# The first pass of a graph kernel: weighted sums with the targets' one-hot stationary and the rows streaming

## The chip, the cores and the metric

The kernel runs on one core of a Trainium2 chip. The metric is the time of one execution on the device, in microseconds; the median of several executions is compared. Engine names are those of the profile: PE is TensorE (PEld its weight loads, PEq and PEldq its sequencer, which hands the instructions on), DVE VectorE, ACT ScalarE, POOL GpSimd, SP SyncE.

## What is computed

Four graph layers follow one another on 3125 nodes of 128 features and 100000 edges. The pass of this document does the first, a graph convolution with a weight that is divided by its spectral norm:

```python
h = jnp.maximum(_layernorm(x, axis=-1), 0.0)
x = x + _L0_gnn_ref(h, edge_index, edge_weight, ...)

# in _L0_gnn_ref
w = jax.nn.sigmoid(edge_wt)
deg = jax.ops.segment_sum(w_a, col_a, num_segments=N)     # with one loop of weight 1 a node
dinv = jnp.where(deg > 0, deg ** (-0.5), 0.0)
norm = dinv[row_a] * w_a * dinv[col_a]
xw = x @ W_sn
msgs = norm[:, None] * xw[row_a]
out = jax.ops.segment_sum(msgs, col_a, num_segments=N) + bias
```

So each edge takes its source's row of `xw`, scaled by the edge's weight, and adds it to its target's row.

## The kernel before

`program` runs its stages one after the other. `prepare` and `sort_edges` sort the edges into 325 cells: a cell is one tile of 128 source nodes (NT = 25 tiles) and one window of 256 target nodes (W = 256, NW = 13 windows). The sorted list has T = 1120 chunks of 128 edges, and every chunk lies in one cell. `chunk_tables` makes, for each chunk, the tile of its sources and the first column of its window, and the node rows `nodes` (`xw` scaled by `dinv`), also split into three bf16 parts that sum to them. `pass_zero`, called "first pass" here, then forms the sums of the first layer, `relation_tables` and `pass_one` (the "second pass") those of the second layer, and `layer2`, `gcn` and `gat` the rest.

In `pass_zero` the unit of work is a batch of 8 chunks (G = 8), and a batch has two quads of 4 (QUAD = 4). Per quad:

- `gather` on PE (line 934): for each chunk three bf16 matmuls, one per part, with the one-hot of the edges' sources stationary and 128 columns of the node table streaming. They sum in the PSUM tile `r_ps` (one bank, 4 x 128 columns) and give each edge its source's row. The place in the table comes from the plan.
- ACT copies `r_ps` into `rows[:, q % 2]` (line 838), and this lets PE go on with the next gather (`rows_out`), as there is one `r_ps`.
- `scatter` on PE (line 943): for each chunk one fp32 matmul with the edges' rows stationary and the weighted one-hot of the targets `od` (256 columns) streaming. The 128 edges are summed over, and the result, features on the partitions and targets in the columns, is added into `sums`, 3200 columns of PSUM over seven banks, at the window's column, which comes from the plan.

DVE makes the one-hots: `oh_src` (line 861) once a batch, `od` (line 866) once a chunk, in two buffers; between them it builds the relation weights `wrel` for the second pass. ACT also stages the edges' fields (line 829). SP loads the source numbers.

PE's order is written out by hand: `gather` of quad q + 1 stands ahead of `scatter` of quad q. In the middle of each batch, between `scatter(i, 2 * b, ...)` and `gather(i, 2 * b + 2, ...)`, `plan_of` (line 921) loads the 16 numbers of the next batch from SBUF into PE's registers. A loop runs over SPAN = 20 batches at a time; of its T // (SPAN * G) = 7 turns the last is written out with constant counts, and one more plan load starts each turn. With NB = 4 buffers the other engines loop over 4 batches at a time.

At the end the sums stand transposed. ACT copies them from PSUM into `sumsT` (the tile `hT`, line 851), bank by bank, and PE turns the 25 tiles back into `sums` with a transpose each (line 973). Then `turned` lets DVE go on (line 908): the sums and the own row times `dinv`, bias, `x`, and the layer norm for the next layer.

In `pass_one` lines 1208 and 1216 do products of a shape like the one that the change introduces: a fp32 half of a one-hot, 128 columns, stationary, and 128 columns streaming, with addresses from registers. A fp32 matmul of the program shows in the trace as two weight loads and two matmuls.

Of the kernel before, what the change touches and what calls it, by code (L numbers as in the profile page):

```python
# [9 lines left out]
ACT = mybir.ActivationFunctionType  # L10
AX = mybir.AxisListType

P = 128
N = 3125
F = 128
# [3 lines left out]
NT = -(-N // P)  # L19
TAIL = N - (NT - 1) * P  # L20
W = 2 * P
# [31 lines left out]
def linker(eng, sem, count):  # L53

    def link(ins):
        count[0] += 1
        ins.then_inc(sem, 1)
        eng.wait_ge(sem, count[0])
        return count[0]
    return link  # L60


def bcast(ap, shape):
    return ap.broadcast_to(shape)
# [19 lines left out]
def root_of_variance(nc, act, var_ready, std_ready, st, nth=1):  # L84
    act.wait_ge(var_ready, nth)
    nc.scalar.activation(st[:, 1, :], st[:, 1, :], ACT.Sqrt).then_inc(std_ready, 1)
# [437 lines left out]
TB = 4  # L524
NTB = -(-NT // TB)
# [239 lines left out]
def pass_zero(nc, A, M, D, sem):  # L765

    with ExitStack() as ctx:
        sb, ps = spaces(nc, ctx, "p0")
        s = lambda name: sem(f"p0_{name}")
        NB = 4  # L770
        QUAD = G // 2
        QUADS = 2 * NB
        SPAN = 20
        assert T % (SPAN * G) == 0
        LOOPS = T // (NB * G)
        LEAD = 3
# [4 lines left out]
        od = sb("one_dst", [P, 2, G, W], F32)  # L781
        rows = sb("rows", [P, 2, QUAD, F], F32)
# [3 lines left out]
        comp, wacc = sb("comp", [P, B], F32), sb("wacc", [P, F], F32)  # L786
        assert (NT - 1) * F == (NW - 1) * W
        parts = M["parts"][:, :, :, :].rearrange("p k t f -> p (k t f)")
        sumsT = M["hT"][:, :, :].rearrange("p t f -> p (t f)")
        xc, sq = M["hT"], M["nodes"]  # L790
        sums = ps("sums", [P, 3584], F32)
        r_ps = ps("r_ps", [P, QUAD, F], F32)
# [2 lines left out]
        gathered, rows_out, summed = s("gathered"), s("rows_out"), s("summed")  # L795
        src_in = [s(f"src_in{b}") for b in range(NB)]
        comp_clear, weights_in, wrel_step = s("comp_clear"), s("weights_in"), s("wrel_step")
        sums_out, turned = s("sums_out"), s("turned")
        block = ctx.enter_context(nc.Block())

        @block.sync
# [24 lines left out]
        @block.scalar  # L826
        def _(act):
            def stage_batch(i, b):
                nc.scalar.activation(stage[:, b % NB, :, :], M["sorted"][:, bass.ds(i * (NB * G) + b * G, G), :],
                                     ACT.Copy).then_inc(stage_ready, 1)  # L830

            def body(i, last):
                for b in range(NB):
                    for h in range(2):
                        q = 2 * b + h
                        act.wait_ge(gathered, i * QUADS + (q + 1 + LEAD))
                        act.wait_ge(summed, i * QUADS + (q - 1 + LEAD))
                        nc.scalar.activation(rows[:, q % 2, :, :], r_ps[:, :, :], ACT.Copy).then_inc(rows_out, 1)
                    if not last:
                        act.wait_ge(dst_ready, i * QUADS + (2 * b + 2))  # L840
                        stage_batch(i, b + NB)

            for b in range(NB):
                stage_batch(0, b)
            with act.Fori(0, LOOPS - 1) as i:
                body(i, False)
            body(LOOPS - 1, True)
            act.wait_ge(summed, LOOPS * QUADS + LEAD)
            for n in range(NTB):
                end = min(512 * n + 512, NT * F)  # L850
                nc.scalar.activation(sumsT[:, 512 * n:end], sums[:, 512 * n:end], ACT.Copy).then_inc(sums_out, 1)
            root_of_variance(nc, act, M["var_ready"], M["std_ready"], M["stats"], 2)

        @block.vector
        def _(v):
            link = linker(v, M["linked"], M["links"])

            def one_hot_sources(i, b):
                v.wait_ge(src_in[b], i * 16 + 16)
                v.wait_ge(gathered, i * QUADS + (2 * b - 2 + LEAD))  # L860
                nc.vector.tensor_scalar(oh_src[:, b % 2, :], srcs[:, b, :], iota_p[:, 0:1], None,
                                        ALU.is_equal).then_inc(src_ready, 1)

            def weighted_targets(b, h):
                for k in range(QUAD * h, QUAD * h + QUAD):
                    ins = nc.vector.tensor_scalar(od[:, b % 2, k, :], M["iota_f"][:, :], stage[:, b, k, D_LOC:D_LOC + 1],  # L866
                                                  stage[:, b, k, W_SIG:W_SIG + 1], ALU.is_equal, ALU.mult)
                ins.then_inc(dst_ready, 1)

            def relation_weights(i, step):  # L870

                v.wait_ge(wrel_step, i * (1 + B) + (step + 1))
                if step == 0:
                    ins = nc.vector.tensor_copy(comp[:, :], wcomp[:, bass.ds(i * B, B)])
                elif step == 1:
                    ins = nc.vector.tensor_scalar(wacc[:, :], wbase[:, 0, :], comp[:, 0:1], None, ALU.mult)
                elif step < B:
                    ins = nc.vector.scalar_tensor_tensor(wacc[:, :], wbase[:, step - 1, :], comp[:, step - 1:step], wacc[:, :],
                                                         ALU.mult, ALU.add)
                else:  # L880
                    ins = nc.vector.scalar_tensor_tensor(M["wrel"][:, bass.ds(i, 1), :], wbase[:, B - 1:B, :], comp[:, B - 1:B],
                                                         wacc[:, :].unsqueeze(1), ALU.mult, ALU.add)
                ins.then_inc(wrel_step, 1)

            def body(i, last):
                for b in range(NB):
                    one_hot_sources(i, b)
                    v.wait_ge(stage_ready, i * NB + (b + 1))
                    v.wait_ge(summed, i * QUADS + (2 * b - 2 + LEAD))
                    for h in range(2):  # L890
                        weighted_targets(b, h)
                        if not last:
                            relation_weights(i, 2 * b + h)
                if not last:
                    relation_weights(i, B)

            v.wait_ge(iota_done, 1)
            link(nc.vector.tensor_copy(iota_p[:, :], iota_i[:, :]))
            nc.vector.memset(wcomp[:, :], 0.0).then_inc(comp_clear, 1)
            v.sem_inc(wrel_step, 1)  # L900
            v.wait_ge(weights_in, 32)
            with v.Fori(0, LOOPS - 1) as i:
                body(i, False)
            body(LOOPS - 1, True)
            v.wait_ge(turned, 1)
            agg = sums[:, 0:NT * F].rearrange("p (t f) -> p t f", f=F)
            full = [P, NT, F]
            x, h = M["x"][:, :, :], M["h"][:, :, :]
            bias = bcast(M["vec"][:, B0, :].unsqueeze(1), full)
            link(nc.vector.tensor_tensor(xc[:, :, :], agg, M["nodes"][:, :, :], ALU.add))  # L910
            link(nc.vector.tensor_tensor(xc[:, :, :], xc[:, :, :], bcast(M["dinv"][:, :].unsqueeze(2), full), ALU.mult))
            link(nc.vector.tensor_tensor(xc[:, :, :], xc[:, :, :], bias, ALU.add))
            link(nc.vector.tensor_tensor(x, xc[:, :, :], x, ALU.add))
            layer_norm(nc, v, link, M["var_ready"], M["std_ready"], h, x, xc[:, :, :], sq[:, :, :], M["stats"], nth=2)

        @block.tensor
        def _(pe):
# [21 lines left out]
            def scatter(i, q, cols):  # L939
                pe.wait_ge(rows_out, i * (2 * SPAN) + (q + 1))  # L940
                pe.wait_ge(dst_ready, i * (2 * SPAN) + (q + 1))
                for k in range(QUAD):
                    ins = nc.tensor.matmul(sums[:, bass.ds(cols[q % 2 * QUAD + k], W)], rows[:, q % 2, k, :],  # L943
                                           od[:, q // 2 % 2, q % 2 * QUAD + k, :], start=False, stop=True, skip_group_check=True)
                ins.then_inc(summed, 1)

            def body(i, last):
# [13 lines left out]
            for n in range(7):  # L961
                ins = nc.tensor.matmul(sums[:, 512 * n:512 * n + 512], M["zeros"][:, 0:P], M["zeros"][:, :],
                                       start=True, stop=True)
# [3 lines left out]
            with pe.Fori(0, T // (SPAN * G) - 1) as i:  # L967
                body(i, False)
            body(T // (SPAN * G) - 1, True)
            for n in range(NTB):  # L970
                pe.wait_ge(sums_out, n + 1)
                for t in range(TB * n, min(TB * n + TB, NT)):
                    ins = nc.tensor.transpose(sums[:, t * F:t * F + F], sumsT[:, t * P:t * P + P], M["ident"][:, :])
            ins.then_inc(turned, 1)


def relation_tables(nc, M, D, sem):
# [816 lines left out]
```

## Time and profile before

| | us |
|---|---|
| median of 3 executions | 4847.19 (4846.65 to 4857.0) |
| the profiled execution | 4841.82 |
| its span | 4839.8 |
| first pass: first to last scatter matmul (line 943) | 1257.5 to 2127.6 |
| PE busy | 3597.2 (74%) |
| DVE busy | 3521.6 (73%) |
| POOL busy | 2023.5 (42%) |
| ACT busy | 1153.5 (24%) |

The span is what the trace covers; the execution's own time is 2 us longer. A page gives the costliest groups as: line, engine, operation, tiles (out<-in), shapes, count, then busy time and mean ns of one, then the engine's idle time just before them and who ended most of it. The view of a line gives shortest, median and longest duration in ns, then the first and last start in us. A timeline gives start and length in us of instructions merged into one row; its length runs to the end of the last one. In windows, each engine has busy time and the number of its instructions, then the granted share of TensorE's clock (1.00 is 2.4 GHz, 0.50 is 1.2 GHz), the DMA share and GB/s. "issue" is idle time in which the engine waited for nothing that the profile shows. Records of matmuls overlap, and a few can be missing.

### The profile page before, as it was taken

What the parts mean: (1) busy time and instruction counts of PE and PEld (TensorE: products, weight loads), DVE (VectorE), ACT (ScalarE), POOL (GpSimd) and SP (SyncE); (2) the same over time, 40 slices, a digit from 0 to 9 for tenths busy, and PEclk for the clock granted to TensorE, in tenths of its full rate; (3) what the DMA queues carried; (4) which work ended last, traced back from release to release, by engine and by line L of the source; (5) the groups of instructions that cost most, each with busy time, mean ns of one, the idle gap of its engine ahead of it and who ended that gap; (6) DMA issues with size and microseconds to landing.
All of it is one profiled execution on the core that took longest, in us unless ns stands there. A gap on an engine that the chain in (4) does not pass through costs nothing. (4 is left out here: it accounts for less than half of the span.)

```text
span 4839.8 us, 94096 instructions
## 1 busy us (share of the span) xinstructions
PE 3597.2 (74%) x25700; PEld 2947.4 (61%) x25704; DVE 3521.6 (73%) x12673; ACT 1153.5 (24%) x2404; POOL 2023.5 (42%) x1913
## 2 busy tenths in 40 slices
PE   3544444543799999969798999999987695576664
PEld 2222222221577777754488999999986685465563
DVE  8888888885555555663598999999972313798997
ACT  0000000000122222213100233344440001466665
POOL 1677777774000000000377777666500000366664
PEclk9755555555899999989899999999998898799997
DMA  2000000002411111106422333344425584122120
GB/s 73 3 3 3 3 3 3 3 3 41 48 42 43 43 43 43 45 16 295 171 74 74 98 116 118 124 133 141 139 98 181 172 265 146 66 66 65 60 65 19
DMA packets 267306, 380.89 MB, mean 79 GB/s; under 512 B 58858, under 2 KB 189968, under 8 KB 263435
## 3 DMA queue, kind: packets, MB, share of 16 engines
q1 hardware_dynamic: 216843, 322.13, 20.4%
q0 software_dynamic: 50176, 54.69, 4.9%
q8 instruction: 209, 3.42, 0.3%
q14 instruction: 78, 0.64, 0.0%
HBM read 229.31 MB, written 147.38 MB: 78 GB/s over the span
## 5 line engine op out<-in xcount | busy, mean ns | idle before, releaser
L1118 POOL DMA_INDIRECT p_rows<-nodes,index x784 | 824.2, 1051 | 1451.7 <-DMA p_releases<-releases 1116.4
L388 POOL DMA_INDIRECT records<-stage,pos x784 | 782.3, 998 | 361.9 <-issue 237.8
L1763 POOL TENSOR_TENSOR gat_pm<-gat_ex,gat_cnt 128x512 f32<-128x512 f32 (+1 forms) x325 | 403.6, 1249 | 867.4 <-ACT gat_ex L1531 840.1
L496 PE MATMUL rank_ps<-oh_cell,rest 128*128 128x328 bf16 x784 | 351.0, 450 | 503.3 <-DVE lin L431 501.9
L1208 PE MATMUL p_banks<-p_weighted_src,p_one_dst 128*128 128x128 f32 x4480 | 662.8, 276 | 0.0
L1216 PE MATMUL p_banks<-p_rows,p_weighted_dst 128*128 x4480 | 608.4, 279 | 30.9 <-issue 29.3
L866 DVE TENSOR_SCALAR p_one_dst<-iota_f,p_stage 128x256 f32<-128x256 f32 x1120 | 385.8, 410 | 333.2 <-PE p_sums L943 333.2
L1208 PEld LDWEIGHTS p_banks<-p_weighted_src,p_one_dst 128*128 128x128 f32 x4480 | 598.2, 192 | 14.8
L1216 PEld LDWEIGHTS p_banks<-p_rows,p_weighted_dst 128*128 128x128 f32 x4480 | 551.3, 194 | 43.0 <-issue 40.7
L943 PE MATMUL p_sums<-p_one_dst,p_rows 128*128 128x256 f32 x2240 | 560.8, 394 | 1.8 <-issue 0.3
L1731 PE MATMUL gat_aps<-gat_haug,gat_pm 128*128 128x129 f32 x2500 | 386.8, 302 | 188.6 <-POOL gat_pm L1763 158.6
L496 PEld LDWEIGHTS rank_ps<-oh_cell,rest 128*128 128x128 bf16 x784 | 104.1, 133 | 642.0 <-issue 573.8
L1731 PEld LDWEIGHTS gat_aps<-gat_haug,gat_pm 128*128 128x128 f32 x2500 | 328.6, 205 | 243.7 <-POOL gat_pm L1763 234.1
L1143 DVE TENSOR_SCALAR p_weighted_dst<-iota_f,p_stage 128x256 f32<-128x256 f32 x1120 | 469.0, 419 | 0.0
L1142 DVE TENSOR_SCALAR p_one_dst<-iota_f,p_stage 128x256 f32<-128x256 f32 x1120 | 402.2, 359 | 87.3 <-PE p_banks L1216 37.8
L943 PEld LDWEIGHTS p_sums<-p_one_dst,p_rows 128*128 128x128 f32 x2240 | 408.8, 192 | 67.9 <-issue 7.0
L1096 ACT ACTIVATE p_cell<-p_banks 128x512 f32<-128x512 f32 x325 | 194.2, 598 | 855.9 <-PE p_banks L1208 850.5
L1144 DVE TENSOR_SCALAR p_weighted_src<-iota_f,p_stage 128x128 f32<-128x128 f32 x1120 | 392.1, 350 | 0.0
L934 PE MATMUL p_r_ps<-parts,p_oh_src 128*128 x3360 | 344.7, 224 | 31.3 <-issue 22.3
L498 PE MATMUL rank_ps<-oh_cell,tri 128*128 128x328 bf16 x784 | 361.3, 462 | 0.0
L934 PEld LDWEIGHTS p_r_ps<-parts,p_oh_src 128*128 128x128 bf16 x3360 | 265.9, 97 | 143.9 <-issue 73.9
L1205 PE MATMUL p_banks<-p_one_dst,p_one_src 128*128 128x256 bf16 x1120 | 313.4, 280 | 53.5 <-DVE p_one_src L1145 41.3
(342 smaller groups left out, 5253.8 us busy)
## 6 DMA issues: line engine op xcount, KB each, us to landing
cells<-p_cell SPq DMA_DIRECT2D x325, 256.0 KB
nodes<-rt_y SPq DMA_DIRECT2D x25, 2048.0 KB, 6.2
l_adj<-cells SPq DMA_DIRECT2D x25, 1664.0 KB, 6.9
gcn_cnt<-cells SPq DMA_DIRECT2D x13, 3200.0 KB, 11.9
gat_cnt<-cells SPq DMA_DIRECT2D x65, 640.0 KB, 4.3
p_srcs<-src_rows SPq DMA_DIRECT2D x140, 256.0 KB, 3.3
records<-stage,pos POOLq DMA_INDIRECT x784, 2.1
p_rows<-nodes,index POOLq DMA_INDIRECT x784
```

The source lines that it names most:

```text
L388: nc.gpsimd.indirect_dma_start(D["records"][:, :], bass.IndirectOffsetOnAxis(ap=pos[b][:, k:k + 1], axis=0), stage[:, b, k, 0:NR], None).t ...
L496: nc.tensor.matmul(acc[k][:, :], M["rest"][0:P, 0:P], oh[:, (q - 1) % NG, k, :], start=False, stop=True, skip_group_check=True)
L934: ins = nc.tensor.matmul(r_ps[:, k, :], oh_src[:, q // 2 % 2, at:at + P], parts[:, bass.ds(offs[q % 2 * QUAD + k] + part * NT * F, F)], st ...
L943: ins = nc.tensor.matmul(sums[:, bass.ds(cols[q % 2 * QUAD + k], W)], rows[:, q % 2, k, :], od[:, q // 2 % 2, q % 2 * QUAD + k, :], start= ...
L1118: nc.gpsimd.indirect_dma_start(rows[:, k % RING, :], None, D["nodes1"][:, :], bass.IndirectOffsetOnAxis(ap=M["index"][:, k:k + 1], axis=0) ...
L1142: nc.vector.tensor_scalar(od[:, j, k, :], M["iota_f"][:, :], f(D_LOC), None, ALU.is_equal)
L1143: nc.vector.tensor_scalar(ow[:, j, k, :], M["iota_f"][:, :], f(D_LOC), f(W_REL), ALU.is_equal, ALU.mult)
L1144: nc.vector.tensor_scalar(os[:, j, k, :], M["iota_f"][:, 0:P], f(S_LOC), f(W_RAW), ALU.is_equal, ALU.mult)
L1208: ins = nc.tensor.matmul(banks[:, bass.ds(slots[k] + (SUMS + W + half * P), P)], od[:, j, k, half * P:half * P + P], os[:, j, k, :], start ...
L1216: ins = nc.tensor.matmul(banks[:, bass.ds(sums[k] + half * F, F)], ow[:, j, k, half * P:half * P + P], rows_flat[:, bass.ds(at[k] * (F // ...
L1731: ins = nc.tensor.matmul(ops[h][:, a, :], pm[:, t % 2, a, h * P:(h + 1) * P], haug[:, t, a, :], start=(t == 0 and a == 0), stop=True, skip ...
L1763: nc.gpsimd.tensor_tensor(pm[:, t % 2, :, 0:n], ex[:, t % 2, :, 0:n], bcast(cnt[b][:, t:t + 1, 0:n], [P, H, n]), ALU.mult).then_inc(pm_don ...
```

## The change

The scatter changes places: each half of `od`, 128 targets, is stationary, and the edges' rows, 128 features, stream. So two matmuls of 128 columns stand for one of 256, the second at `half * F` columns further on, and the sums come out with targets on the partitions, as DVE needs them. ACT's copies, PE's transposes, `sumsT` and two semaphores go, and DVE waits for the last scatter (`summed`).

```diff
--- before.py
+++ after.py
@@ -786,7 +786,6 @@
         comp, wacc = sb("comp", [P, B], F32), sb("wacc", [P, F], F32)
         assert (NT - 1) * F == (NW - 1) * W
         parts = M["parts"][:, :, :, :].rearrange("p k t f -> p (k t f)")
-        sumsT = M["hT"][:, :, :].rearrange("p t f -> p (t f)")
         xc, sq = M["hT"], M["nodes"]
         sums = ps("sums", [P, 3584], F32)
         r_ps = ps("r_ps", [P, QUAD, F], F32)
@@ -795,7 +794,6 @@
         gathered, rows_out, summed = s("gathered"), s("rows_out"), s("summed")
         src_in = [s(f"src_in{b}") for b in range(NB)]
         comp_clear, weights_in, wrel_step = s("comp_clear"), s("weights_in"), s("wrel_step")
-        sums_out, turned = s("sums_out"), s("turned")
         block = ctx.enter_context(nc.Block())
 
         @block.sync
@@ -845,10 +843,6 @@
             with act.Fori(0, LOOPS - 1) as i:
                 body(i, False)
             body(LOOPS - 1, True)
-            act.wait_ge(summed, LOOPS * QUADS + LEAD)
-            for n in range(NTB):
-                end = min(512 * n + 512, NT * F)
-                nc.scalar.activation(sumsT[:, 512 * n:end], sums[:, 512 * n:end], ACT.Copy).then_inc(sums_out, 1)
             root_of_variance(nc, act, M["var_ready"], M["std_ready"], M["stats"], 2)
 
         @block.vector
@@ -902,7 +896,7 @@
             with v.Fori(0, LOOPS - 1) as i:
                 body(i, False)
             body(LOOPS - 1, True)
-            v.wait_ge(turned, 1)
+            v.wait_ge(summed, LOOPS * QUADS + LEAD)
             agg = sums[:, 0:NT * F].rearrange("p (t f) -> p t f", f=F)
             full = [P, NT, F]
             x, h = M["x"][:, :, :], M["h"][:, :, :]
@@ -940,8 +934,10 @@
                 pe.wait_ge(rows_out, i * (2 * SPAN) + (q + 1))
                 pe.wait_ge(dst_ready, i * (2 * SPAN) + (q + 1))
                 for k in range(QUAD):
-                    ins = nc.tensor.matmul(sums[:, bass.ds(cols[q % 2 * QUAD + k], W)], rows[:, q % 2, k, :],
-                                           od[:, q // 2 % 2, q % 2 * QUAD + k, :], start=False, stop=True, skip_group_check=True)
+                    for half in range(2):
+                        ins = nc.tensor.matmul(sums[:, bass.ds(cols[q % 2 * QUAD + k] + half * F, F)],
+                                               od[:, q // 2 % 2, q % 2 * QUAD + k, half * P:half * P + P], rows[:, q % 2, k, :],
+                                               start=False, stop=True, skip_group_check=True)
                 ins.then_inc(summed, 1)
 
             def body(i, last):
@@ -967,11 +963,6 @@
             with pe.Fori(0, T // (SPAN * G) - 1) as i:
                 body(i, False)
             body(T // (SPAN * G) - 1, True)
-            for n in range(NTB):
-                pe.wait_ge(sums_out, n + 1)
-                for t in range(TB * n, min(TB * n + TB, NT)):
-                    ins = nc.tensor.transpose(sums[:, t * F:t * F + F], sumsT[:, t * P:t * P + P], M["ident"][:, :])
-            ins.then_inc(turned, 1)
 
 
 def relation_tables(nc, M, D, sem):
```

PE, first pass, in the loop: the scatter of a batch's first quad and the plan load behind it. A row ISA is here the register operation that works out a dynamic address; `p_sums`, `p_rows`, `p_one_dst` and `p_r_ps` are the tiles `sums`, `rows`, `od` and `r_ps`. Before:

```order
L943 ISA [waits p0_dst_ready,p0_rows_out]
L943 MATMUL p_sums<-p_one_dst,p_rows 128x256
...
L943 MATMUL p_sums<-p_one_dst,p_rows 128x256
L921 ISA
L921 TENSOR_LOAD p_plan
L928 REGISTER_ALU
L930 REGISTER_ALU [waits p0_src_ready]
L934 ISA [waits p0_rows_out]
L934 MATMUL p_r_ps<-parts,p_oh_src 128x128
```

With the change:

```order
L938 ISA [waits p0_dst_ready,p0_rows_out]
L938 MATMUL p_sums<-p_rows,p_one_dst 128x128
L938 ISA
L938 MATMUL p_sums<-p_rows,p_one_dst 128x128
...
L938 MATMUL p_sums<-p_rows,p_one_dst 128x128
L915 ISA
L915 TENSOR_LOAD p_plan
L922 REGISTER_ALU
L924 REGISTER_ALU [waits p0_src_ready]
L928 ISA [waits p0_rows_out]
```

Between the first row and the plan's ISA stood 4 pairs of ISA and MATMUL, and now stand 8. The rest keeps its order.

PE, end of the first pass, from its last scatter on. Before:

```order
L943 MATMUL p_sums<-p_one_dst,p_rows 128x256
L973 MATMUL p_sums<-ident,hT 128x128 [waits p0_sums_out]
L973 MATMUL p_sums<-ident,hT 128x128 x3
...
```

The 25 transposes (line 973) are gone with the change, and DVE's first read of the sums waits differently. Before:

```order
L910 TENSOR_TENSOR hT<-p_sums,nodes 128x3200 [waits p0_turned]
```

With the change:

```order
L904 TENSOR_TENSOR hT<-p_sums,nodes 128x3200 [waits p0_summed]
```

So ACT and PE no longer stand between the last scatter and DVE.

## Rows read from the trace of the kernel before

**Rows 1.** The page's costliest groups, two of the first pass; columns as told above
```profile
L866 DVE TENSOR_SCALAR p_one_dst<-iota_f,p_stage 128x256 f32<-128x256 f32 x1120 | 385.8, 410 | 333.2 <-PE p_sums L943 333.2
...
L943 PE MATMUL p_sums<-p_one_dst,p_rows 128*128 128x256 f32 x2240 | 560.8, 394 | 1.8 <-issue 0.3
```

**Rows 2.** The view of line 943 over the whole run (PEldq: PE's sequencer)
```profile
L943 PE MATMUL p_sums<-p_one_dst,p_rows x2240: 379/379/791, 1257.5 to 2127.6; 128*128 128x256 f32 x187
...
L943 PEldq FUSED_REGOPS  x1120: 37/37/42, 1257.4 to 2125.6; - x187
```

**Rows 3.** Busy time of each engine in stretches of the first pass
```profile
core 0: us, PE busy (x) PEld busy (x) DVE busy (x) ACT busy (x) POOL busy (x), PEclk, DMA share, GB/s
...
1382.00:1390.00 8.00, 7.52 (x40) 6.03 (x41) 0.49 (x1) 1.34 (x3) 0.00 (x0) 0.65 0.14 33
...
1398.00:1500.00 102.00, 101.71 (x678) 79.88 (x677) 61.43 (x190) 22.03 (x49) 0.00 (x0) 1.00 0.14 44
```

**Rows 4.** Timeline of one batch, all engines
```profile
1601.12 0.87 PEld L934 LDWEIGHTS p_r_ps<-parts,p_oh_src 128*128 128x128 bf16 x12
...
1601.61 1.38 DVE L866 TENSOR_SCALAR p_one_dst<-iota_f,p_stage 128x256 f32<-128x256 f32 x4 [1.64 <-PE p_sums L943]
1601.95 1.60 PEld L943 LDWEIGHTS p_sums<-p_one_dst,p_rows 128*128 128x128 f32 x8
1602.01 1.95 PE L943 MATMUL p_sums<-p_one_dst,p_rows 128*128 128x256 f32 x8
...
1603.89 1.50 PEld L934 LDWEIGHTS p_r_ps<-parts,p_oh_src 128*128 128x128 bf16 x12 [0.34 <-issue]
...
1605.64 0.60 ACT L838 ACTIVATE p_rows<-p_r_ps 128x512 f32<-128x512 f32 x1 [2.70 <-PE p_r_ps L934]
```

**Rows 5.** PE's sequencer in the same batch, by line, in order of time
```profile
L934 PEldq FUSED_REGOPS  x12: 37/46/51, 1600.2 to 1601.6; - x12
...
L943 PEldq FUSED_REGOPS  x4: 37/40/42, 1601.8 to 1602.2; - x4
...
L921 PEldq FUSED_REGOPS  x2: 51/51/51, 1602.3 to 1608.4; - x2
...
L921 PEldq TENSOR_LOAD <-p_plan x2: 1102/1104/1105, 1602.5 to 1608.5; - x2
...
L934 PEldq FUSED_REGOPS  x12: 37/46/51, 1603.8 to 1605.2; - x12
...
L943 PEldq FUSED_REGOPS  x4: 37/40/42, 1605.5 to 1605.8; - x4
...
L930 PEldq ALU_OP  x1: 32/32/32, 1605.9 to 1605.9; - x1
...
L934 PEldq FUSED_REGOPS  x1: 37/37/37, 1606.3 to 1606.3; - x1
```

**Rows 6.** Timeline of line 1216 in the second pass
```profile
2900.13 1.06 PE L1216 MATMUL p_banks<-p_rows,p_weighted_dst 128*128 x8
...
2900.02 0.97 PEld L1216 LDWEIGHTS p_banks<-p_rows,p_weighted_dst 128*128 128x128 f32 x8
```

**Rows 7.** Timeline of the end of the first pass
```profile
2124.29 3.67 PE L943 MATMUL p_sums<-p_one_dst,p_rows 128*128 128x256 f32 x16
...
2128.00 3.21 ACT L851 ACTIVATE hT<-p_sums 128x512 f32<-128x512 f32 x7 [2.91 <-PE p_sums L943]
...
2128.65 3.21 PE L973 MATMUL p_sums<-ident,hT 128*128 128x128 f32 x25 [0.69 <-ACT hT L851]
2131.90 3.49 DVE L910 TENSOR_TENSOR hT<-p_sums,nodes 128x3200 f32<-128x3200 f32 x1 [11.25 <-PE p_sums L973]
```

**Rows 8.** Timeline of PE at one turn of its loop
```profile
1382.47 1.59 PEld L934 LDWEIGHTS p_r_ps<-parts,p_oh_src 128*128 128x128 bf16 x12 [4.85 <-issue]
...
1384.19 3.65 PE L943 MATMUL p_sums<-p_one_dst,p_rows 128*128 128x256 f32 x8
```

## The prediction

> **What bounds the kernel now.** I read the page's costliest groups first: the change is in the scatter of the first pass, line 943, the dearest matmul there, and DVE's weighted one-hots (line 866) wait 333.2 us for it [rows 1]. So DVE has room in this pass, and nothing on ACT, POOL or the DMA queues is long beside it. The matmuls of line 943 run from 1257.5 to 2127.6, some 870 us for 140 batches of 8 chunks [rows 2]; a batch is two gathers and two scatters, 6.0 to 6.1 us. By the stretch from 1398 on, PE is busy 101.71 of 102 us at a granted clock of 1.00, the 2.4 GHz level [rows 3]: taken so, the array looks like the bound. But a matmul's record holds its latency too. What the array is given, I take from the distances between starts: the last 16 scatter matmuls stand in 3.67 us and the last record is 0.38 long, so (3.67 - 0.38) / 15 = 0.219 us each [rows 7]; 12 gather loads in 0.87 us at 0.10 for the last are 0.07 each [rows 4]. A batch is then 16 x 0.219 + 24 x 0.07 = 5.2 us at most, of 6.05. Something else closes the loop.
>
> It is PE's sequencer. One batch of it [rows 5]: the first gather's 12 register operations (one ahead of each matmul with an address from the plan) start from 1600.2 to 1601.6; the scatter's 4 from 1601.8 to 1602.2; at 1602.3 the plan's address, at 1602.5 the load of 16 registers, 1.105 us; only at 1603.8, when it is over, the second gather's first, to 1605.2; the second scatter's 4 from 1605.5 to 1605.8; at 1605.9 the sum for the next wait, and at 1606.3 the next gather. ACT's copy of the second gather runs from 1605.64 for 0.60, to 1606.24 [rows 4]: the next gather waits for that. The second gather's 12 weight loads are spread over 1.50 us where the first's took 0.87 [rows 4]: they come as fast as they are issued, 0.127 us apart. The plan loads follow each other at 6.0 us (1602.5, 1608.5) [rows 5]. The chain is thus: issue gather, issue scatter, load plan, issue gather, its last matmul, ACT's copy, and again. The scatter's own matmuls are not in it; its issue is, once in full and once beside ACT's copy.
>
> **The change, part by part.** (1) Scatter: each of 1120 chunks has two matmuls of 128 columns for one of 256. The order of PE shows 8 register operations and 8 matmuls between gather and plan load where there were 4 and 4, and the wait still stands on a register operation. Added: 4 issues a scatter, 1120 in all. The price of one, from the distances in the sequencer: 1605.5 to 1605.9 is 4 steps, 0.10 to 0.12 (the row rounds); 1601.8 to 1602.3 again 4 steps, 0.125; the gather's 11 steps in 1.4 us, 0.127 [rows 5]. I take 0.12, so 1120 x 0.12 = **+134 us** before what is hidden; ends 0.10 and 0.128, 112 and 143.
>
> (2) What hides part of it. In the first scatter of a batch nothing does: the plan load stands right behind it, and the gather behind that reads its registers. In the second, the sequencer is done at 1605.9 + 0.1 and waits until 1606.3 for ACT: some 0.25 us are free, and 4 x 0.12 = 0.48 come. That cover differs from batch to batch; I credit 0.2 us x 140 = **-28 us**; ends 0 and 0.25 x 140 = 35. Past it the second scatter's issue, and no more ACT's copy, is what releases the next gather.
>
> (3) The array. A fp32 matmul shows as two loads and two matmuls of 128 columns. The nearest rows of that shape, with one-hots stationary and rows streaming, are line 1216's in the second pass: 8 matmuls in 1.06 us and 8 loads in 0.97, so (1.06 - 0.275) / 7 = 0.112 us each [rows 6]. A scatter goes from 8 x 0.219 = 1.75 to 16 x 0.112 = 1.79 us. A batch is then 2 x 1.79 + 24 x 0.07 = 5.3 us of a forecast 6.05 + 0.96 - 0.2 = 6.8. I cost it at nothing, since the issue covers it; without that cover it is (1), rival B.
>
> (4) The end. Between the last scatter matmul (2124.29 + 3.67 = 2127.96) and DVE's first read of the sums at 2131.90 lie ACT's seven copies and the 25 transposes [rows 7]. All go; DVE waits for the last scatter itself: **-3.9 us**. The two last scatters stand together and there the array binds: 32 x 0.112 - 16 x 0.219 = +0.1, dropped. ACT's square root waits for DVE in both.
>
> (5) The loop's ends. The PE loop turns 6 times; at the one shown the loads stop for 4.85 us, and the scatter behind it takes 3.65 us instead of 1.95 [rows 8], with a granted clock of 0.65 in the 8 us from 1382 [rows 3]. The body grows by 160 issues (20 batches x 8). I leave the stop as it is; if it grew in proportion to the body it would be some 1.3 us x 6 = 8 us, for the upper end. DVE: its one-hots wait 1.64 us for the scatter before them [rows 4], and it is busy 61.43 of 102 us [rows 3], 3.6 of 6.05 a batch; nothing comes to wait for it. DMAs and POOL: no change.
>
> Sum: 134 - 28 - 4 = **+102 us**. The profiled execution took 4841.8 us, which gives 4944; the median of the runs is 5 us above it, and by that the forecast is **4949 us**. The change of a measurement that can be told from none is about 0.2%, 10 us.
>
> The trace shows the first register operation of the second gather 1.3 us after the start of the plan load, behind its end, and a gather's first held back to ACT's end at 1606.24 [rows 4, 5]. The Trainium skill (Advanced Engine Details and Errata, Sequencer Loop) says that engine instructions are pushed into a queue and wait there for their semaphores, and that others can be read and queued while a control instruction executes. By that rule the added issues would run ahead of the array, and the sum would be that of rival B or C. The trace bears it out only for plain matmuls, since here each carries a register operation, and those stand in order behind load and wait.
>
> **Rivals.** *B, the array binds.* The added issues are free and the array's stream sets the time. Per scatter +0.04 us by matmuls (1.79 against 1.75); by the loads, 8 in 1.60 us before (0.20 each [rows 4]) against 0.111, it is 16 x 0.111 - 8 x 0.20 = 0.18. 280 x 0.04 to 0.18 = 11 to 50, the middle 30, less 4: +26, **4873 us**. For it: PE busy at nearly 100% [rows 3]. Against: loads 0.128 apart in each second gather [rows 4]. 5%.
>
> *C, not slower: the issues are absorbed and only the end is seen.* Place: the sequencer at the plan load. If a second half's issue costs little, because its address is the first's plus a constant, the scatter's issue stays inside ACT's copy and the array's 0.85 us of room per batch takes the +0.04: -4 us, **4843 us**. It decides below (28 + 4) / 1120 = 0.03 us per added issue. Against: the gather's second and third parts are also a plan entry plus a constant, and cost 0.127 [rows 5]. 5%, with all else that could make it faster.
>
> *D, the clock falls.* With PE busy less of the time the granted clock could be at 1.2 GHz in far more than the turns. A scatter behind the stop took nearly twice its 1.95 us [rows 8]; with the stream of (3) doubled, a batch takes 10.6 us and not 6.8, +3.8 x 140 = 532 on top of the forecast, **some 5480 us** if throughout. For it: the clock is low behind the loop's stop. Against: that stop is 4.85 us [rows 8], and the new gaps are 0.5 us each. 3%.
>
> **Numbers.** Forecast 87%, B 5%, C 5%, D 3%. The forecast's own bounds: 112 - 35 - 4 = +73 and 143 - 0 - 4 + 8 = +147, so 4920 to 4994. These hold nearly all of the 87%; B, C and D stay outside, 13%. Range **4918 to 4995 us**. Faster by over 0.2%: 2% (of C's 5); within: 5% (C's other 3, and the low end of B, 2); slower: 93%.
>
> **What would show it.** After: plan loads 6.7 to 6.8 us apart; in the sequencer 8 register operations of the scatter, some 0.12 apart; between the first scatter's last matmul and the second gather's first load a gap of about 0.5 us, put down to issue; PE's busy share of the pass down; ACT's copies no longer what a gather waits for; line 943's group at 4480 matmuls, each 0.27 us long and 0.112 apart in a full queue; DVE's read of the sums right behind the last matmul. Wrong it is if the batches stay at 6.1 us, or if the scatter's register operations come nearer than 0.1 us, or if the clock of the stretch is below 0.9.

## The result, and the profile after

The change makes the kernel slower: 4951.8 us median of 4 executions, against 4846.9 us for the kernel before, +104.9 us. The ratio is 1.0215 with a 95% interval of 1.0196 to 1.0233. The forecast was 4949 us. The two profiled executions are 4951.94 and 4841.82 us, 110 us apart.

The page after, with the lines that answer to [rows 1]:

```profile
span 4949.9 us, 99642 instructions
...
L860 DVE TENSOR_SCALAR p_one_dst<-iota_f,p_stage 128x256 f32<-128x256 f32 x1120 | 385.1, 407 | 448.3 <-PE p_sums L938 448.3
...
L938 PE MATMUL p_sums<-p_rows,p_one_dst 128*128 128x128 f32 x4480 | 582.7, 284 | 2.9 <-issue 0.3
...
L928 PE MATMUL p_r_ps<-parts,p_oh_src 128*128 x3360 | 356.0, 226 | 83.1 <-issue 74.1
```

The scatter (now line 938) has 4480 matmul records for 2240 and its busy time hardly rises, 560.8 to 582.7 us. What rises is waiting: DVE's for the scatter by 115 us, and PE's own idle time ahead of the gather (now line 928), which is put down to issue, 74.1 us; before, it was 22.3, in five waits at the loop's turns. The view of the scatter's line over the whole run, and the windows, answer to [rows 2, 3]:

```profile
L938 PE MATMUL p_sums<-p_rows,p_one_dst x4480: 274/275/576, 1255.8 to 2240.8; 128*128 128x128 f32 x195
L938 PEldq FUSED_REGOPS  x2240: 42/44/46, 1255.7 to 2239.1; - x187
```

```profile
1398.00:1500.00 102.00, 95.30 (x820) 83.06 (x819) 51.79 (x159) 20.09 (x45) 0.00 (x0) 0.98 0.12 37
```

PE is busy 95.30 of 102 us where it was 101.71, and the granted clock stays at 0.98. From the first scatter matmul to DVE's read of the sums it was 2131.90 - 1257.5 = 874.4 us and is now 2241.07 - 1255.8 = 985.3, +110.9: the pass alone holds all of the 110 us.

One batch of the timeline, beside [rows 4]:

```profile
1600.95 2.05 PE L938 MATMUL p_sums<-p_rows,p_one_dst 128*128 128x128 f32 x16
1600.99 0.60 ACT L836 ACTIVATE p_rows<-p_r_ps 128x512 f32<-128x512 f32 x1 [3.37 <-PE p_r_ps L928]
1602.72 0.77 PEld L928 LDWEIGHTS p_r_ps<-parts,p_oh_src 128*128 128x128 bf16 x12
...
1603.66 2.05 PE L938 MATMUL p_sums<-p_rows,p_one_dst 128*128 128x128 f32 x16
...
1606.22 1.51 PEld L928 LDWEIGHTS p_r_ps<-parts,p_oh_src 128*128 128x128 bf16 x12 [0.70 <-issue]
1606.22 1.64 PE L928 MATMUL p_r_ps<-parts,p_oh_src 128*128 x12 [0.52 <-issue]
```

And PE's sequencer in that batch, from the views of the scatter's and the gather's line, the sum for a wait (line 924) and the plan load's line, beside [rows 5]:

```profile
L924 PEldq ALU_OP  x1: 32/32/32, 1601.9 to 1601.9; - x1
...
L928 PEldq FUSED_REGOPS  x12: 42/46/46, 1601.9 to 1603.3; - x12
...
L938 PEldq FUSED_REGOPS  x8: 42/44/46, 1603.6 to 1604.4; - x8
...
L915 PEldq FUSED_REGOPS  x2: 46/46/46, 1604.7 to 1611.5; - x2
L915 PEldq TENSOR_LOAD <-p_plan x2: 1105/1106/1106, 1604.8 to 1611.6; - x2
...
L928 PEldq FUSED_REGOPS  x12: 42/46/46, 1606.1 to 1607.5; - x12
```

The scatter of the first quad now holds the sequencer from 1603.6 to 1604.7, twice as long as before; the plan load starts so much later, and the second gather's first register operation comes behind it, at 1606.1. The array has by then run dry: the scatter's matmuls end at 1605.71 and the gather's start at 1606.22, 0.52 us. Plan loads are 6.8 us apart for 6.0. And the first gather of a batch no longer waits for ACT: ACT's copy ends at 1601.59, the sum for the next wait is done at 1601.9 and the gather's register operations start right there. The rest of the loop looks the same. From the gather's last register operation to the plan's address the median over the loop's 120 plan loads is 0.71 us before and 1.24 after, 0.13 for each of the 4 added issues. The first register operation of a batch's first gather comes 0.04 us behind the end of ACT's copy before (median), and 0.36 behind it after. The end of the pass, beside [rows 7]:

```profile
2237.20 3.83 PE L938 MATMUL p_sums<-p_rows,p_one_dst 128*128 128x128 f32 x32
...
2241.07 3.49 DVE L904 TENSOR_TENSOR hT<-p_sums,nodes 128x3200 f32<-128x3200 f32 x1 [8.38 <-PE p_sums L938]
```

DVE's read stands 0.04 us behind the last scatter matmul; it was 3.9.

### The profile page after: what moved, and what is told of

It is laid out like the page before. It is cut to its first block and busy times, and to the rows that moved or that the text cites. A ratio compares the mean times of both kernels' runs of the same rounds, so it can differ in the third digit from the quotient of the medians.

```text
span 4949.9 us, 99642 instructions
## 1 busy us (share of the span) xinstructions
PE 3656.7 (74%) x27918; PEld 3067.4 (62%) x27919; DVE 3522.9 (71%) x12673; ACT 1150.2 (23%) x2397; POOL 1996.3 (40%) x1913
## 5 line engine op out<-in xcount | busy, mean ns | idle before, releaser
L1109 POOL DMA_INDIRECT p_rows<-nodes,index x784 | 798.5, 1018 | 1584.1 <-DMA p_releases<-releases 1226.9
L860 DVE TENSOR_SCALAR p_one_dst<-iota_f,p_stage 128x256 f32<-128x256 f32 x1120 | 385.1, 407 | 448.3 <-PE p_sums L938 448.3
L938 PE MATMUL p_sums<-p_rows,p_one_dst 128*128 128x128 f32 x4480 | 582.7, 284 | 2.9 <-issue 0.3
L938 PEld LDWEIGHTS p_sums<-p_rows,p_one_dst 128*128 128x128 f32 x4480 | 530.7, 194 | 38.2 <-issue 11.8
L1134 DVE TENSOR_SCALAR p_weighted_dst<-iota_f,p_stage 128x256 f32<-128x256 f32 x1120 | 456.5, 408 | 0.0
L1133 DVE TENSOR_SCALAR p_one_dst<-iota_f,p_stage 128x256 f32<-128x256 f32 x1120 | 387.8, 346 | 83.1 <-PE p_banks L1207 34.7
L928 PE MATMUL p_r_ps<-parts,p_oh_src 128*128 x3360 | 356.0, 226 | 83.1 <-issue 74.1
L1135 DVE TENSOR_SCALAR p_weighted_src<-iota_f,p_stage 128x128 f32<-128x128 f32 x1120 | 377.0, 337 | 0.0
L836 ACT ACTIVATE p_rows<-p_r_ps 128x512 f32<-128x512 f32 x280 | 167.3, 598 | 809.0 <-PE p_r_ps L928 809.0
```

The source lines that it names most:

```text
L928: ins = nc.tensor.matmul(r_ps[:, k, :], oh_src[:, q // 2 % 2, at:at + P], parts[:, bass.ds(offs[q % 2 * QUAD + k] + part * NT * F, F)], st ...
L1109: nc.gpsimd.indirect_dma_start(rows[:, k % RING, :], None, D["nodes1"][:, :], bass.IndirectOffsetOnAxis(ap=M["index"][:, k:k + 1], axis=0) ...
L1133: nc.vector.tensor_scalar(od[:, j, k, :], M["iota_f"][:, :], f(D_LOC), None, ALU.is_equal)
L1134: nc.vector.tensor_scalar(ow[:, j, k, :], M["iota_f"][:, :], f(D_LOC), f(W_REL), ALU.is_equal, ALU.mult)
```

## The experiments

The theory: PE's sequencer sets the pass's time, through the number of matmuls with addresses from registers and through the plan load behind them. The main rival: the array does, by its loads and matmuls. Where a pass is compared below, it is the time from the first scatter matmul to DVE's read of the sums in the profiled execution: 874.4 us in the kernel before, 985.3 in the changed one. Each kernel's ratio is to the kernel before on the same chip; that one's median was 4840.9 to 4841.9 us there.

**The split without the change of sides, in both quads, in the first, in the second.** The kernel before, its scatter cut in two:

```diff
-                    ins = nc.tensor.matmul(sums[:, bass.ds(cols[q % 2 * QUAD + k], W)], rows[:, q % 2, k, :],
-                                           od[:, q // 2 % 2, q % 2 * QUAD + k, :], start=False, stop=True, skip_group_check=True)
+                    pieces = 2 if q % 2 == 0 else 1
+                    wide = W // pieces
+                    for half in range(pieces):
+                        ins = nc.tensor.matmul(sums[:, bass.ds(cols[q % 2 * QUAD + k] + half * wide, wide)], rows[:, q % 2, k, :],
+                                               od[:, q // 2 % 2, q % 2 * QUAD + k, half * wide:half * wide + wide],
+                                               start=False, stop=True, skip_group_check=True)
```

(this is the first quad alone; the others have `pieces = 2` and `pieces = 2 if q % 2 else 1`).

> The kernel before, with each scatter matmul cut into two of 128 streaming columns; rows stay stationary, and copies and transposes at the end stay. Same issues and same count of array steps as the change, other orientation. Sequencer theory: the change's time with the end back, 4952 + 4 = 4956 us, plan loads 6.9 us apart. Rival, orientation (the one-hots as weights are what is dear): close to the kernel before, 4847 to 4870.

> The kernel before, with only the scatter of each batch's first quad cut in two. Sequencer theory: the plan load stands right behind it, nothing hides its 4 issues of 0.12 to 0.13: 140 x 0.5 = +70 us, some 4918 us. Rival, array bound: half of what both together cost, +55, the same as for the second quad.

> The kernel before, with only the scatter of each batch's second quad cut in two. Sequencer theory: 0.2 us of the 0.5 lie beside ACT's copy, 140 x 0.3 = +42 us, some 4889 us, clearly less than for the first quad. Rival, array bound: the same as for the first quad, +55 (4902).

Measured: both 4960.2 us, 1.0249 (1.0231 to 1.0267), +119; first 4911.4, 1.0152 (1.0132 to 1.0171), +70.5; second 4887.4, 1.0098 (1.0078 to 1.0118), +46.5. Plan loads, in the views of line 921 of the kernels cut in both, in the first and in the second:

```profile
L921 PEldq TENSOR_LOAD <-p_plan x1: 1107/1107/1107, 1605.3 to 1605.3; - x1
```

```profile
L921 PEldq TENSOR_LOAD <-p_plan x2: 1102/1104/1107, 1600.4 to 1606.9; - x2
```

```profile
L921 PEldq TENSOR_LOAD <-p_plan x2: 1102/1104/1107, 1599.7 to 1606.1; - x2
```

The one cut in both has its load before this at 1598.4, so 6.9, 6.5 and 6.4 us. By the medians the split alone costs 14 us more than the change (119 for 105). The copies and transposes, which it still has, are 4 of them, and the intervals of the two ratios touch. The traces decide it: the pass takes 988.1 us with the split (1249.0 to 2237.1) and 985.3 with the change, 2.8 apart where the end alone is 3.9. So whether the one-hots or the rows are the weights makes next to no difference. The same 560 matmuls cost 70.5 us ahead of the plan load, 0.126 us each, and 46.5 us ahead of the wait for ACT. The intervals of the two don't overlap, and the passes say the same, +76.7 (1250.6 to 2201.7) and +47.1 us (1249.0 to 2170.5). So 24 to 30 us, some 0.2 us a batch, lie beside ACT's copy. To the array both places are the same.

**Half the array's work at the same number of issues.** The changed kernel, each scatter matmul with 64 targets as weights and 64 features streaming:

```diff
-                        ins = nc.tensor.matmul(sums[:, bass.ds(cols[q % 2 * QUAD + k] + half * F, F)],
-                                               od[:, q // 2 % 2, q % 2 * QUAD + k, half * P:half * P + P], rows[:, q % 2, k, :],
+                        ins = nc.tensor.matmul(sums[0:P // 2, bass.ds(cols[q % 2 * QUAD + k] + half * F, F // 2)],
+                                               od[:, q // 2 % 2, q % 2 * QUAD + k, half * P:half * P + P // 2], rows[:, q % 2, k, 0:F // 2],
```

> The changed kernel, with every scatter matmul at half size both ways (64 targets stationary, 64 features streaming; the other targets and features are left out of the sums). Same number of issues, about half the array's work in the scatter. Sequencer theory: no change against the changed kernel, 4952 us, plan loads 6.9 us apart. Rival, array bound: a scatter loses up to 0.9 us, 280 x 0.9 = 250 us less, and anything under 4930 speaks for a share of the array.

Measured 4945.1 us, 1.0215 (1.0196 to 1.0234): the change's ratio to the last digit, with a PE that is busy 84.29 of the 102 us from 1398 and at a granted clock of 0.87 there. Its plan loads are 6.8 us apart, as in the changed kernel:

```profile
1398.00:1500.00 102.00, 84.29 (x830) 69.46 (x828) 54.67 (x169) 19.50 (x44) 0.00 (x0) 0.87 0.12 37
```

```profile
L915 PEldq TENSOR_LOAD <-p_plan x2: 1103/1104/1105, 1599.3 to 1606.1; - x2
```

Neither the work nor the clock of the array shows in the time.

**One plan load for 20 batches.**

```diff
-                        then = plan_of(i, b + 1, 0, 2 * G if b < SPAN - 1 else QUAD)
+                        then = now
```

> The changed kernel, with the plan loaded only at the start of each 20 batches and its 16 registers used for all of them (sums of the first layer go to wrong tiles and windows). Nothing of the array's work changes. Sequencer theory: 1.35 us less a batch in the chain until the array binds at 5.3 to 5.5, so about 1.35 x 133 = 180 us less than the change, some 4770 us, also under the kernel before. Rival, array bound: as the change, 4945 to 4952.

Measured 4700.3 us, 0.9709 (0.9695 to 0.9724): 245 us under the 4945 that the change's ratio gives on this chip, and under the kernel before. The array's work is that of the change. But more than the plan load went: with the same registers for 20 batches, nearly all register operations are gone too, of the gather 3180 of 3360 and of the scatter 2128 of 2240:

```profile
L928 PEldq FUSED_REGOPS  x180: 37/46/51, 1245.3 to 1885.2; - x180
...
L938 PEldq FUSED_REGOPS  x112: 42/44/46, 1250.1 to 1886.4; - x112
```

So the run takes away the sequencer's work as a whole. It shows that the array was not the bound, and doesn't tell what the plan load alone costs. PE's timeline:

```profile
1502.20 2.00 PE L938 MATMUL p_sums<-p_rows,p_one_dst 128*128 128x128 f32 x16
...
1504.04 0.83 PE L928 MATMUL p_r_ps<-parts,p_oh_src 128*128 x12
...
1504.71 2.00 PE L938 MATMUL p_sums<-p_rows,p_one_dst 128*128 128x128 f32 x16
```

Now the array binds, and shows its own price: 2.51 us a quad, 5.02 a batch. Both the forecast and this expectation had it at 5.3 to 5.5, as the gather's steps were taken at 0.07 us; without a wait they are shorter, the 0.77 us of 12 loads in the profile after being (0.77 - 0.10) / 11 = 0.061. The expectation took 1.35 us a batch off a chain of 6.9, which would leave 5.5 with the register operations still there. They are not, so the sequencer runs ahead and the array's 5.02 is reached: that is why the gain is 245 us and not 180. With the sequencer ahead, the changed scatter costs nothing that would make this kernel slow.

**The same 16 matmuls a batch without their register operations.**

```diff
-                        ins = nc.tensor.matmul(sums[:, bass.ds(cols[q % 2 * QUAD + k] + half * F, F)],
+                        ins = nc.tensor.matmul(sums[:, (2 * k + half) * F:(2 * k + half) * F + F],
```

> The changed kernel, with the scatter's matmuls at fixed columns of the sums (the sums go to the wrong windows): 16 register operations a batch go, the 16 matmuls stay, and the wait stands on a matmul and no more on a register operation. If the price of an issue is the register operation and its place in the sequencer: a plain matmul costs 0.06 or less, 16 x 0.065 = 1.0 us less a batch, 5.5 to 5.9 us, -140 to -190, some 4760 to 4810 us. Rival, the price is that of handing a matmul on, whatever its address: as the change, 4945 to 4952.

Measured 4776.3 us, 0.9864 (0.9849 to 0.988), 169 us under the changed kernel's ratio on this chip: 1.2 us a batch, or 0.075 for each of the 16 issues. The number of matmuls is not what costs, but the address that is worked out for each in the sequencer. In its batch from 1502.5 on:

```profile
L928 PEldq FUSED_REGOPS  x12: 42/46/46, 1502.5 to 1503.9; - x12
...
L915 PEldq FUSED_REGOPS  x1: 46/46/46, 1504.4 to 1504.4; - x1
```

The 8 plain matmuls of the first scatter are handed on between 1503.9 and 1504.4; over the loop the median from the gather's last register operation to the plan's address is 0.30 us, and was 1.24 in the changed kernel. That is 0.94 of the 1.2 us a batch. In the second scatter ACT's copy binds again: it ends at 1502.49, and the gather's first register operation is the one at 1502.5. How much of the 0.94 us is the register operations and how much the wait that no longer stands on one, no run separates.

**The end alone.** The kernel before without ACT's copies and PE's transposes, DVE waiting for `summed`; the first layer's sums stay transposed.

> The kernel before without ACT's copies and PE's transposes at the end (the first layer's sums stay transposed, so later values are wrong): the end alone. Expected -3.9 us against the kernel before on the same chip, within what can't be told from no change; the trace should show DVE's read of the sums right behind the last scatter. Rival: the copies and transposes are hidden, 0; both are in the interval, so the trace decides.

Measured 4834.4 us, 0.9985 (0.9976 to 0.9994), -6.8 us by the medians, -2.9 to -11.6 by the interval, which holds the 3.9. Its last scatter matmul starts at 2124.2 with 0.38 us to go, and DVE reads at 2124.6:

```profile
L939 PE MATMUL p_sums<-p_one_dst,p_rows x2240: 379/379/789, 1253.4 to 2124.2; 128*128 128x256 f32 x187
...
L906 DVE TENSOR_TENSOR hT<-p_sums,nodes x1: 3492/3492/3492, 2124.6 to 2124.6; 128x3200 f32<-128x3200 f32 x1
```

**Fewer issues in the gather.** If the sequencer binds, the gather's 12 matmuls a quad are the larger part of it. One fp32 matmul a chunk, from the fp32 table, needs 4, though it gives the array more work than three bf16 ones (4 x 0.224 = 0.90 us for 12 x 0.056 to 0.061):

```diff
-        oh_src = sb("oh_src", [P, 2, G * P], BF16)
+        oh_src = sb("oh_src", [P, 2, G * P], F32)
-        parts = M["parts"][:, :, :, :].rearrange("p k t f -> p (k t f)")
+        table = M["nodes"][:, :, :].rearrange("p t f -> p (t f)")
-                    for part in range(3):
-                        ins = nc.tensor.matmul(r_ps[:, k, :], oh_src[:, q // 2 % 2, at:at + P],
-                                               parts[:, bass.ds(offs[q % 2 * QUAD + k] + part * NT * F, F)],
-                                               start=(part == 0), stop=(part == 2))
+                    ins = nc.tensor.matmul(r_ps[:, k, :], oh_src[:, q // 2 % 2, at:at + P],
+                                           table[:, bass.ds(offs[q % 2 * QUAD + k], F)], start=True, stop=True)
```

The split of the table in `chunk_tables` goes too. Once in the kernel before, once in the changed one:

> The kernel before, with the gather as one fp32 matmul a chunk from the fp32 node table and a fp32 one-hot of the sources, for three bf16 ones; the split of the table into three parts goes. The gather's issues fall from 12 to 4. Sequencer theory: 2 us less a batch in the sequencer (6.05 to 4.1), so now the array binds, 16 x 0.219 + 16 x 0.112 = 5.3 us; 0.75 x 140 = 105 and some 10 to 15 for the split: some 4725 us. Rival, array bound: the gather's array time rises from 0.67 to 0.9 us a quad, +60 us less the split, 4890.

> The changed kernel with the same fp32 gather. Sequencer theory: 2 us less a batch (6.9 to 4.9 to 5.1), under the array's 32 x 0.112 + 16 x 0.112 = 5.4 us; so with the gather's issues gone the change should cost next to nothing against the same gather in the kernel before: 5.4 for 5.3 is +14, the end -4, some 4735 us, within 20 us of the other. Rival: the added issues still cost their 0.5 to 0.8 us a batch, +70 to +110 against the other.

Measured 4698.2 us, 0.9699 (0.9685 to 0.9712), in the kernel before, -143.7 us: the lowest ratio of the study, and it beats both kernels. In the changed one 4737.5 us, 0.9783 (0.9769 to 0.9796), also faster than both, but 39 us behind the other. PE in the first and in the second of them:

```profile
1503.18 1.60 PEld L934 LDWEIGHTS p_sums<-p_one_dst,p_rows 128*128 128x128 f32 x8
...
1504.80 1.08 PEld L926 LDWEIGHTS p_r_ps<-nodes,p_oh_src 128*128 128x128 f32 x8
...
1505.80 1.60 PEld L934 LDWEIGHTS p_sums<-p_one_dst,p_rows 128*128 128x128 f32 x8
```

```profile
1504.91 1.87 PEld L929 LDWEIGHTS p_sums<-p_rows,p_one_dst 128*128 128x128 f32 x16
...
1507.59 1.87 PEld L929 LDWEIGHTS p_sums<-p_rows,p_one_dst 128*128 128x128 f32 x16
```

A quad takes 2.62 us in the one (1503.18 to 1505.80) and 2.68 in the other (1504.91 to 1507.59), both in a full array. The +0.06 x 280 = +17 us is what the array pays for the change (+14 was expected), and the end gives 3.9 back; the 0.8 us a batch of the sequencer are gone, which was the question. The second came out as expected (4735). The first came out 27 us under its 4725, and with it the expectation of 20 us between the two missed. From their first scatter matmul to the last it is 732.4 us (1251.0 to 1983.4) and 775.4 (1250.6 to 2026.0), 26 more than those 17. The waits of the second show where 17.1 of the 26 lie; the first has none of the kind on PE:

```profile
PE p_r_ps L920 <- issue: 17.1, 5, 4.7
```

These are the stops at the loop's turns [rows 8]. The sequencer's rows show what they are, the branch at the end of PE's loop body. Its five jumps back and its exit, in the kernel before, in the first and in the second:

```profile
L967 PEldq COMPARE_BRANCH  x6: 83/4474/4772, 1376.5 to 2009.4; - x6
```

```profile
L958 PEldq COMPARE_BRANCH  x6: 83/215/218, 1353.3 to 1877.3; - x6
```

```profile
L954 PEldq COMPARE_BRANCH  x6: 79/3582/5127, 1355.7 to 1917.9; - x6
```

In the fp32 gather with the old scatter a jump takes 0.22 us, and in the kernel before, the changed one and the second here it takes 3.3 to 5.1. So the stop is not covered there by a lead of the sequencer: it doesn't happen. That kernel loses the 22.3 us of the kernel before at its turns, most of the 27 that it came out under its expectation. Its loop body is the shortest, 16 matmuls a batch for 24 in the second; that the length decides is a guess, and no run was made for it. Of the 26 us, the 9 that are left stay unexplained. Leaving out the table's parts was expected to give 10 to 15 us by itself and gave none: its DVE work is gone, but the first pass's PE work begins at 1236.8 as in the other kernels (1235.0 to 1243.5). The profile puts PE's wait before that down to its sequencer, 7.16 us; why, stays open.

## Why the prediction was right, point by point

- **The bound.** Right: the sequencer's chain, and not the array, for all that PE was busy 99.7% of a stretch. Shown by half the array's work (no change), by the same array's work with hardly any plan loads and register operations (-245 us), and by the fp32 gather, which has more array work and fewer issues (-144 us). The share of the plan load alone was not measured by a run; the trace has 1.105 us for it, with the next gather behind.
- **Added issues, +134.** The mechanism is shown by the splits; the size was a little low. 70.5 us for 560 unhidden issues is 0.126 each, so 1120 x 0.126 = 141, and 0.13 by the sequencer's own distances. The register operations last 42 to 46 ns where the old scatter's lasted 37.
- **Cover by ACT's copy, -28.** Measured 70.5 - 46.5 = 24 by the medians, each of which has an interval of some 10 us either way, and 76.7 - 47.1 = 30 by the passes. The place was right: only the second scatter's.
- **The array, 0.** Right; with a full array the difference is 0.06 us a quad, between the two that the text gave for rival B (0.04 by matmuls, 0.18 by loads). Wrong was the gather's step, 0.07 for 0.06 us; it stood in no term of the sum, but made the array look nearer than it was.
- **The end, -3.9.** Right by the trace.
- **The loop's turns, 0.** PE's longest wait put down to issue is 4.4 us after and was 4.9, and the branch's median 3.8 for 4.5. Nothing of the 8 us for a longer body is seen. The text counted six stops; there are five, as the sixth branch leaves the loop in 0.08 us.
- **The sum.** 141 - 24 - 4 = 113 by the measured terms, 102 by the forecast, 110 to 111 in the profiled executions and 105 between the medians. That the medians are within 3 us of the forecast is in part luck: the terms were 8 to 11 us low, and the profiled execution of before was 5 us under its median, while that of after was at its own.
- **The rivals.** B and C both let the added issues run ahead of the array; half the array's work excludes B, the measured time C. Of D, a fall of the clock: it is 0.98 in the changed kernel, and even the 0.87 of the half-work kernel cost no time.
- The rule of the Trainium skill that was weighed there (Advanced Engine Details and Errata, Sequencer Loop: others can be queued while a control instruction executes) would have hidden the issues. Of matmuls with addresses from registers the traces show otherwise: the gather's first register operation stands behind the plan load, at 1603.8 before and 1606.1 after. The prediction's sentence that the trace bears the rule out for plain matmuls was too strong. In this pass of the kernel before every matmul of the loop has a register operation, and no run has a plain matmul behind a plan load within a batch. What the run with fixed columns shows is that 8 plain matmuls are handed on in 0.3 us, well ahead of the 2.02 us that the array takes for them.

## What to carry to other kernels

Where matmuls take addresses from registers, add up PE's sequencer as an engine of its own: here 0.12 to 0.13 us for each such matmul, in both sizes tried, 1.1 us for a load of 16 registers, and every wait that stands on a register operation. Then cutting a matmul in two costs an issue even where the array has the same work, and three cheap matmuls can be worse than one dear one: the fp32 gather took 3% off the whole kernel. A PE that is busy by its records can still be waiting to be fed; the distances between starts, and a run with half the array's work, tell. And count in the trace what an experiment took away: keeping the plan's registers for 20 batches also removed 5308 register operations, so its 245 us are not the price of the loads.

## What the runs showed of the hardware that was not expected

- Halving weights and columns of 2240 fp32 matmuls changed the kernel's ratio by nothing (1.0215 in both), while the granted clock of the stretch fell from 0.98 to 0.87.
- The stop at each turn of the loop (4.85 us [rows 8], a low clock behind it) is not seen on the array in the fp32 gather with the old scatter: granted clock 1.00 and PE busy 100 of 100 us in its windows from 1300 on. The branch back takes 0.22 us there, and 3.3 to 5.1 us in the kernels before and after and in the same gather with the split scatter, where five stops remain, up to 4.7 us.
- The plan load of 16 registers takes 1.1 us in all kernels; the shortest, 0.33 us, are of the same line, which also loads 4 at a time.
